# Wider zero products, rearranged engine orders, and probabilities scaled on VectorE

## What was changed

Three parts. First, `keep_clock` multiplies zeros of 64 by 256 columns in place of 64 by 64, in 6, 5 and 4 products in place of 22, 20 and 14. Second, ScalarE's scaling of the probabilities (four operations a unit) leaves all steps; VectorE's entry D, one operation a unit, which was there for the last pair alone, now follows the inverse N in all of them. Third, the lists are rearranged: in the steps of the loop ScalarE's GH 0 moves from before T 0 to behind E 3, VectorE's fold G 0 from before QA 3 to behind M 2, and GpSimd's GL 0 to behind QB 5; in the tail some entries change places. TensorE's lists stay.

```diff
-ACT_STEP = [("A", 0), ("E", 0), ("E", 1), ("V", 0), ("D", 0), ("D", 1), ("GH", 0), ("T", 0), ("T", 1),
-            ("V", 1), ("E", 2), ("X", 0), ("X", 1), ("E", 3), ("PH", 0), ("D", 2), ("D", 3),
+ACT_STEP = [("A", 0), ("E", 0), ("E", 1), ("V", 0), ("T", 0), ("T", 1), ("V", 1),
+            ("E", 2), ("X", 0), ("X", 1), ("E", 3), ("GH", 0), ("PH", 0),
             ("GH", 1), ("T", 2), ("T", 3), ("V", 2), ("X", 2), ("X", 3), ("V", 3), ("GH", 2),
             ("GR", 0)]
...
-DVE_STEP = [("M", 0), ("M", 1), ("QA", 0), ("N", 0), ("QA", 1), ("N", 1), ("QA", 2), ("G", 0),
-            ("QA", 3), ("M", 2), ("M", 3), ("P", 0), ("XL", 0), ("XL", 1), ("QA", 4), ("N", 2),
-            ("G", 1), ("QA", 5), ("N", 3), ("W", 0), ("W", 1), ("QA", 6), ("XL", 2), ("XL", 3),
+DVE_STEP = [("M", 0), ("M", 1), ("QA", 0), ("N", 0), ("D", 0), ("QA", 1), ("N", 1), ("D", 1), ("QA", 2), ("QA", 3),
+            ("M", 2), ("G", 0), ("M", 3), ("P", 0), ("XL", 0), ("XL", 1), ("QA", 4), ("N", 2),
+            ("D", 2), ("G", 1), ("N", 3), ("D", 3), ("QA", 5), ("W", 0), ("W", 1), ("QA", 6), ("XL", 2), ("XL", 3),
             ("G", 2), ("QA", 7), ("W", 2), ("W", 3)]
...
-POOL_STEP = [("A", 0), ("QB", 1), ("GL", 0), ("QB", 3), ("PG", 0), ("PL", 0), ("GL", 1), ("QB", 5),
+POOL_STEP = [("A", 0), ("QB", 1), ("QB", 3), ("PG", 0), ("QB", 5), ("GL", 0), ("PL", 0), ("GL", 1),
              ("GL", 2), ("QB", 7), ("GT", 0)]
...
-            (1, "R", 0), (1, "T", 2), (1, "T", 3), (1, "X", 2), (1, "ZR", 0), (1, "X", 3),
+            (1, "T", 2), (1, "T", 3), (1, "R", 0), (1, "ZR", 0), (1, "X", 2), (1, "X", 3),
...
-            (1, "D", 2), (1, "W", 0), (1, "N", 3), (1, "D", 3), (1, "W", 1), (1, "ZV", 0),
+            (1, "D", 2), (1, "W", 0), (1, "N", 3), (1, "W", 1), (1, "D", 3), (1, "ZV", 0),
...
-                    if kind == "D":
-                        act.wait_ge(exped, unit + 1)
-                        act.wait_ge(summed, unit + 1)
-                        for b in range(4):
-                            last = act.activation(probs[:, n % 2, b * 128:b * 128 + 128],
-                                                  probs[:, n % 2, b * 128:b * 128 + 128],
-                                                  ACT.Identity, scale=row_inv[:, n % 2, b:b + 1])
-                        last.then_inc(p_scaled, 1)
...
-                    pe.matmul(bank[1][0:WIN, 0:WIN], k_t[:, 0, 0, 0:WIN], k_t[:, 0, 1, 0:WIN],
-                              start=True, stop=True)
+                    pe.matmul(bank[1][0:WIN, 0:4 * WIN], k_t[:, 0, 0, 0:WIN],
+                              k_t[:, :, :, 0:WIN], start=True, stop=True)
...
-            keep_clock(22)
+            keep_clock(6)
...
-            keep_clock(20)
+            keep_clock(5)
...
-            keep_clock(14)
+            keep_clock(4)
```

More of the change, by code:

```diff
@@ L58 @@
            (1, "W", 3)]
-ACT_TAIL = [(0, "A", 0), (0, "E", 0), (0, "E", 1), (0, "V", 0), (0, "D", 0), (0, "D", 1),
[2 rows of a table removed]
+ACT_TAIL = [(0, "A", 0), (0, "E", 0), (0, "E", 1), (0, "V", 0), (0, "V", 1), (0, "T", 0), (0, "T", 1), (0, "E", 2), (0, "X", 0), (0, "X", 1),
[1 row of a table added]
             (0, "X", 2), (0, "X", 3), (1, "E", 0), (1, "E", 1), (0, "V", 2), (1, "T", 0),
             (1, "T", 1), (1, "X", 0), (1, "X", 1), (1, "E", 2), (0, "V", 3), (1, "E", 3),
[1 row of a table removed]
[1 row of a table added]
             (1, "U", 0), (1, "ZK", 0), (1, "ZK", 1), (1, "U", 1)]
-DVE_TAIL = [(0, "M", 0), (0, "M", 1), (0, "QA", 0), (0, "N", 0), (0, "QA", 1), (0, "N", 1),
+DVE_TAIL = [(0, "M", 0), (0, "M", 1), (0, "QA", 0), (0, "N", 0), (0, "D", 0), (0, "QA", 1), (0, "N", 1),
[1 row of a table added]
             (0, "QA", 2), (0, "M", 2), (0, "M", 3), (0, "QA", 3), (0, "XL", 0), (0, "XL", 1),
[1 row of a table removed]
[1 row of a table added]
             (0, "W", 1), (0, "QA", 6), (0, "QA", 7), (0, "XL", 2), (0, "XL", 3), (1, "M", 0),
```

## What the kernel has to compute

```python
h = layernorm(x) * (1 + ca) + sa
x = x + ga * attention(h)        # RMS norm, 16 heads of 128, LoRA on q, k, v, o, RoPE
h = layernorm(x) * (1 + cb) + sb
x = x + gb * moe(h)              # 8 experts, top 2, and a shared one; silu(h) * g

# in attention: a window of 64 keys
scores = einsum('bhqd,bhkd->bhqk', Q, K) / sqrt(DH)
attn = softmax(scores + mask, axis=-1)
out = einsum('bhqk,bhkd->bhqd', attn, V)
```

## Baseline

| what | value |
|---|---|
| time, median of 3 (lowest to highest) | 455.25 us (455.22 to 455.74) |
| the profiled execution's own time | 456.82 us |
| its span | 455.0 us |
| TensorE busy | 427.8 us (94%) |
| VectorE busy | 293.5 us (65%) |
| ScalarE busy | 233.9 us (51%) |
| GpSimd busy | 206.4 us (45%) |
| granted TensorE clock, mean | 0.974 |

### Its profile

One profiled execution on the slowest core, in us unless ns is written; L12 is line 12 of the kernel. 1 busy time (PEld: TensorE's weight loads), 2 busy tenths in 40 slices (PEclk: granted clock), 3 DMA queues, 4 the chain that ended last, 5 costly groups with the idle time before them and its releaser, 6 DMA issues.

```text
span 455.0 us, 11026 instructions
## 1 busy us (share of the span) xinstructions
PE 427.8 (94%) x4277; PEld 378.4 (83%) x4279; DVE 293.5 (65%) x521; ACT 233.9 (51%) x644; POOL 206.4 (45%) x165
## 2 busy tenths in 40 slices
PE   8899887999889999969999999998899999999996
PEld 6787776989778889858998998898788888888885
DVE  3879744587557577528658656777956456656654
ACT  3352845368457557516836836747473333443431
POOL 0059997455535365355455453620332424324400
PEclk9599998999999999989999999999969999999999
DMA  8921430330340060060033031004220534233112
GB/s 220 333 92 36 89 128 2 86 131 1 88 131 1 13 193 13 12 192 17 1 88 128 1 88 42 2 4 121 88 71 14 129 107 139 81 118 90 46 48 92
DMA packets 15215, 37.27 MB, mean 82 GB/s; under 512 B 2368, under 2 KB 6912, under 8 KB 14720
## 3 DMA queue, kind: packets, MB, share of 16 engines
q1 hardware_dynamic: 15024, 36.59, 27.7%
q10 hardware_dynamic: 144, 0.00, 0.0%
HBM read 27.63 MB, written 1.08 MB: 63 GB/s over the span
## 4 chain that ended last, share of the span: by engine, by line
PE 64%; POOL 11%; issue 8%; DVE 7%; DMA 4%; ACT 4%; SPq 1%; DVEq 0%; POOLq 0%; ACTq 0%
PE bank L1161 38%; PE bank L1411 8%; PE bank L1350 6%; PE bank L1321 5%; ACT probs L716 2%; POOL w_lo L279 2%; PE bank L1335 2%; DMA probs<-in_lora_all 2%; POOL lora_p L464 2%; DMA w_raw<-in_w_qkv 2%; PE bank L1234 1%; POOL k_t L459 1%; POOL q_t L459 1%; POOL res L496 1%; DVE rot_b L871 1%
## 5 line engine op out<-in xcount | busy, mean ns | idle before, releaser
L1161 PE MATMUL bank<-hi_t,w_hi 128*128 128x512 f32 x240 | 97.5, 406 | 1.2 <-DVE rot_b L873 0.8
L1161 PE MATMUL bank<-lo_t,w_hi 128*128 128x512 f32 x240 | 95.4, 397 | 0.0
L1161 PE MATMUL bank<-hi_t,w_lo 128*128 128x512 f32 x240 | 94.5, 394 | 0.0
L707 ACT ACTIVATE probs<-probs,neg_max 128x128 f32<-128x128 f32 x128 | 49.6, 391 | 44.6 <-DVE neg_max L1001 44.6
L279 POOL TENSOR_TENSOR w_lo<-w_raw,w_hi 128x512 fp32r<-128x512 f32 x23 | 30.2, 1314 | 76.9 <-ACT w_hi L606 50.0
L1161 PEld LDWEIGHTS bank<-hi_t,w_hi 128*128 128x128 f32 x240 | 46.1, 192 | 10.9 <-issue 1.6
L1161 PEld LDWEIGHTS bank<-hi_t,w_lo 128*128 128x128 f32 x240 | 45.8, 191 | 10.4
L1161 PEld LDWEIGHTS bank<-lo_t,w_hi 128*128 128x128 f32 x240 | 46.2, 192 | 6.7
L526 POOL TENSOR_TENSOR w_lo<-w_raw,w_hi 128x512 fp32r<-128x512 f32 x14 | 18.6, 1327 | 66.4 <-ACT w_hi L687 66.4
L871 DVE SCALAR_TENSOR_TENSOR rot_a<-bank,cos_sb 128x512 f32<-128x512 f32 x32 | 21.9, 685 | 32.6 <-PE bank L1161 32.0
L1321 PE MATMUL bank<-k_t,q_t 64*64 64x128 f32 x1024 | 33.2, 281 | 7.7 <-issue 7.7
(11 more groups left out here) (144 smaller groups left out, 1108.4 us busy)
## 6 DMA issues: line engine op xcount, KB each, us to landing
w_raw<-in_w_qkv SPq DMA_DIRECT2D x8, 768.0 KB, 7.0
v_off<-v_sb SPq DMA_DIRECT2D x7, 512.0 KB, 6.1
w_raw<-in_w_up SPq DMA_DIRECT2D x14, 256.0 KB, 4.1
lora_raw<-in_lora_pairs SPq DMA_DIRECT2D x9, 384.0 KB, 3.5
v_off<-v_sb SPq DMA_DIRECT2D x7, 448.0 KB, 4.0
x_sb<-gates SPq DMA_DIRECT2D x10, 256.0 KB, 3.8
wo_raw<-in_w_o SPq DMA_DIRECT2D x8, 256.0 KB, 6.9
wo_raw<-in_w_down SPq DMA_DIRECT2D x14, 128.0 KB, 3.9
```

What stands on the lines that cost most here:

```text
L707: last = act.activation(probs[:, n % 2, b * 128:b * 128 + 128], probs[:, n % 2, b * 128:b * 128 + 128], ACT.Exp, bias=neg_max[:, n % 2, b: ...
L1161: last = pe.matmul(dst, lhs(a, at), rhs(b, at), start=n == 1, stop=n == 3 * len(contraction), **more)
```

## Timing with the edit

New time over old: 1.0037, so close to no change.

The changed kernel is slower. Over 20 runs of each, it takes 456.98 us (median; 454.32 to 459.07) against 454.75 us (452.67 to 456.67) before; the ratio is 1.0037, with a 95% interval of 1.0019 to 1.0055. (The 455.25 us given above for the time before is the median of three of these runs.) The profiled execution of the kernel before (456.82 us) is longer than any of its 20 timed runs, and that of the changed kernel (456.63 us) an ordinary one, so the two spans are almost equal (455.0 and 454.8 us); what is read from the pair is where the time lies, not its sum.

The account below looks back on a forecast made before the run. TensorE, busy 428 of 455 us, was taken as the bound. Gains of 2.5 (head) + 3 (probabilities) + 2.1 (late copy) = 7.6 us, less 1 us for VectorE's new work, gave 448.6 us, range 443.0 to 453.5.

Parts of the forecast that it names:

- the 2.5 us for the head: Before the loop: wider zeros keep TensorE's clock up through the LoRA products; about half of 4.5 us won.
- the 2.1 us for a late copy: First step: TensorE's one wait for a turned block that ScalarE copies late goes entirely, 2.1 us.
- 3 us for scaled probabilities: Steps: VectorE's scaling, 0.69 us each, follows its inverse at once; about 3 of TensorE's 3.9 us of waits won.
- The forecast for lists and scaling: Steps: 3 us of probability waits plus 2.1 us of late copy, less 1 us for VectorE's delayed rotations and folds.
- The way to the other side: All seven steps: late VectorE makes TensorE wait 1 to 2 us, head clock falls; about 459 us; slower by over 0.2%: 0.07.

## Looking back

### Why the prediction was wrong

The prediction was 448.6 us, faster; the kernel takes 456.98 us and is slower by 0.37%. Some of its terms were off: of the 2.5 us for the head 1.6 were there when the first score started, the 2.1 us for a late copy came whole, and of 3 us for scaled probabilities the waits show 0.4. These misses alone would have left a faster kernel: the new lists and VectorE's scaling, without the wide zeros, measured -2.8 us. What turned it round is something that had no term at all. The prediction says that TensorE's "own order of products is not changed" and so only the arrival of its inputs matters; the number of instructions ahead of the loop was put at nothing. The diff removes 41 products of zeros there, 164 of TensorE's records (a record is one instruction in the trace; a product of zeros is two weight loads and two products). That changes no order, but it moves all that comes behind them within the blocks of 16 KB in which TensorE's instructions are loaded.

**The main cause of the measured outcome** is this place of the loop. TensorE's records show it standing still with nothing to wait for when it branches back: before, once at each of two branches (3.3 and 4.4 us); after, twice at each (11.4 us in all), the second time after exactly 25 products of the scores, and then at a low clock (means of 0.50 to 0.80 of full speed in the next 15 us). The four steps around the two branches take 154.13 us in place of 146.92, 7.2 us more, which is more than the change wins elsewhere. The wide zeros alone, in the kernel before, took 459.52 us against 454.53 us, +5.0 us, with the same second standstill after 25 products; all else of the change alone took 451.71 us, -2.8 us; the sum agrees with the measured +2.2 us within the intervals. What shows that it is the place and not the width or the clock of the zeros: the changed kernel with the same columns of zeros in 23 products more took 439.68 us, with no standstill and no block of TensorE's instructions loaded in the second and third turn of the loop, and with ten further products, again without a column more, 444.78 us, with 18 blocks loaded in that time and standstills of 4.3 us.

What the runs do not show directly is how many blocks the engine keeps. By records, one turn of the loop is 1,740 of them. The break after 25 products, with as many weight loads, says that some 52 records of the loop lie in its first block in the changed kernel. The Trainium skill (Runtime: NRT & Kernel Launch, section Instruction fetch mechanics) says that TensorE has 128 KiB for instructions, 2,048 of them, refilled in blocks of 256, and that a taken branch whose target lies outside the current window of two pages makes the engine wait for a fetch. By the figure of 256 an estimate: the loop begins at place 204 of a block in the changed kernel (256 - 52), at 112 in the kernel before and wherever 164 records more stand ahead, at 40 with 23 products more than in the changed kernel, at 80 with ten more than that, at 20 with five fewer than that; 1,740 records behind 40 or 20 end within seven blocks (1,792), behind 80, 112 and 204 in an eighth. The traces of all eight kernels that ran agree: those whose loop by this count lies in seven blocks load none in its second and third turn, the others 17 or 18 packets between 110 and 250 us. With the window of two pages the traces do not agree: a whole loop of seven blocks ran twice more with no packet on the queue.

**The forecast for the head: 2.5 us, because wider zeros keep the clock up.** The 2.5 us were half of 4.5 us of TensorE's work, which is 2.25. In the trace the first projection does come 2.5 us earlier (23.72 in place of 26.25 us), and the clock is 0.68 and 0.93 where it was 0.50; at the first score of the first step 1.6 us are left (45.06 against 46.70 us). The reason given is not borne out. TensorE's LoRA products, with the idle time ahead of them in brackets, in the kernel before, in the changed kernel with the old narrow zeros, and in the changed kernel with 24 narrow zeros in the first place and 256 columns in the second:

```profile
12.84 5.46 PE L1234 MATMUL bank<-lora_raw,probs 32*128 32x256 f32 x12 [2.54 <-issue]
...
11.10 2.82 PE L1226 MATMUL bank<-lora_raw,probs 32*128 32x256 f32 x12 [1.23 <-issue]
...
12.83 5.43 PE L1228 MATMUL bank<-lora_raw,probs 32*128 32x256 f32 x12 [2.28 <-issue]
```

So with narrow zeros they also ran at full speed, and with wide ones just ahead of them at half (0.50 from 12.9 us, for 10.2 us, as before). What went with it was TensorE's idle time ahead of those products: 2.5 and 2.3 us in the two traces where the clock fell at once, 0.4 to 1.9 us in the six others, where they took 2.8 to 3.0 us. That is a pattern in single traces and not isolated.

**The forecast for the steps: 2.1 us for the late copy, and 3 of 3.9 us for the scaled probabilities.** The first came whole: the wait is gone from the trace. The second was sized too well: 3.5 us of waits for probabilities are left. In the first step they fell from 2.9 to 2.0 us and in the loop's other steps from 1.0 us to none, but in the last two pairs of heads 1.5 us are new. The term priced VectorE's scaling at 0.69 us, from an operation that adds the mask to a bank. The scaling reads both its operands from SBUF and took 1.00 us in the mean, so that VectorE got 29 us of work in place of 19. The timelines of VectorE and GpSimd show what goes with it: a scaling that starts beside a rotation on GpSimd takes 1.80 us.

```profile
93.00 1.80 DVE L1024 TENSOR_TENSOR probs<-probs,row_inv 128x512 f32<-128x512 f32 x1
...
92.97 1.30 POOL L457 TENSOR_TENSOR q_t<-rot_a 128x512 f32<-128x512 f32 x1 [4.20 <-DVE rot_a L865]
94.21 1.74 POOL L459 TENSOR_TENSOR q_t<-rot_b 128x512 f32<-128x512 f32 x1
```

Of the 32 scalings the 20 with no GpSimd operation beside them took 0.68 to 0.69 us; of the 12 others eleven took 0.96 to 1.81 us. The Trainium skill (SBUF — State Buffer, section Who interferes with whom) says that a tensor_tensor with both inputs in SBUF contends with GpSimd's reads; the trace agrees, with 0.69 against 1.80 us. Three of the four waits that are left (1.00, 1.02 and 0.57 us) stand behind such a scaling, of 1.61, 0.96 and 1.63 us. The fourth (0.94 us, in the last pair) stands behind a scaling of 0.68 us that started late: the rearranged list of the tail has the sum W 1 ahead of the last D, and W 1 waited for TensorE first.

What lists and scaling win lies in the first step. In the pair of kernels with 24, 10 and 4 products of zeros, which have no standstills, it takes 41.28 us with the old lists (45.72 to 87.00) and 38.35 us with the new ones (44.59 to 82.94), while the four steps behind it differ by 0.4 us; with the old narrow zeros and with the wide ones the first step is shorter by 5.7 and 1.2 us, in single traces. The forecast for lists and scaling (3 + 2.1 - 1 = 4.1 us) stands against 2.8 us measured with the old zeros and 3.1 us in the pair without standstills.

**The way to the other side** was named as VectorE becoming the late engine, with about 459 us. The time ended near it (456.98 us), but by another way, so that the nearness is luck: with VectorE's new work in place and the loop well laid the kernel took 439.68 us, the fastest of all.

### What to carry to other kernels

An engine that stands with nothing to wait for at the first operation behind a branch back may be waiting for its instructions; look at the instruction queue in that stretch, and count how many blocks are loaded in a second turn of the loop. In this case the loop nearly fitted, and the number of instructions ahead of it decided: removing operations that cost next to nothing made the kernel slower (5.0 us), and laying the loop well was worth more (11.8 us) than the change that was being tested. Time such a change with the place of the loop held, or the place is what is measured; and price an operation by a row that reads the same memories beside the same neighbours.

### What the hardware showed that was not expected

- A standstill at a taken branch of TensorE lasted 2.1 to 4.4 us in the kernels that had one, and a second one behind it, after 25 products, 1.2 to 2.5 us; after a packet of instructions had arrived it took TensorE 1.3 to 1.7 us to go on.
- The loop of 1,740 TensorE records ran its second and third turn with no packet on the instruction queue, or, shifted by 40 records, with 18. No kernel showed anything between the two.
- In the changed kernel's trace the two standstills at a branch were followed by the granted clock of 0.50 for 6.8 us at the first and 10.2 us at the second. Against the changed kernel without standstills the four steps around both branches took 17.3 us more (154.13 - 136.81), some 6 us on top of the 11.4 us of idle time.
